# Attention's output product, the norm and the experts joined in one block, with folded gate columns

## The diff under test

The block of the output product and the call of `layer_norm` between attention and experts go. `experts` begins with the own batch in two halves of 256 tokens: output product, residual addition, centring, square, mean, Ln, Exp, multiplication. For the other seven batches nothing is normalised. The gate matrix is padded to 32 columns and multiplied by the centring matrix (`g_x`), and the transposed `W_o` is multiplied with that (`g_z`); for each batch `g_x` goes over `x` and `g_z` over the attention values, both added up in 32 rows of a PSUM tile that holds four batches. A token's values there differ from the normalised ones by a positive factor, which does not change the largest. ScalarE copies the two tiles, TensorE turns them by 8 transposes, and VectorE takes maximum and difference for each set of four batches. The weights of expert 0 and the small weights are loaded at the start of the same block, where they were loaded during the norm.

```diff
@@ -587,26 +587,6 @@
                         nc.gpsimd.tensor_tensor(prob[i % PROBS][:].rearrange("p b q -> p q b"), ex[plain_rank(n) % EXS][:],
                                                 rec[i % EXS][:].rearrange("p (q b) -> p q b", b=1).broadcast_to([P, P, B]),
                                                 ALU.mult).then_inc(prob_ready, 1)
-
-    with nc.cleanup_on_exit():
-        sb, ps, sem = places(nc, tag + "o")
-        wo, = weights("wo")
-        z_ps = [ps(f"z{u}", [P, S]) for u in range(4)]
-        z_made, z_ready = sem("z_made"), sem("z_ready")
-        with nc.Block() as block:
-            @block.tensor
-            def _(pe):
-                for b in range(B):
-                    if b >= 4:
-                        pe.wait_ge(z_ready, b - 3)
-                    nc.tensor.matmul(z_ps[b % 4][:], wo[:], m.zt[:, b * S:(b + 1) * S], start=True, stop=True).then_inc(z_made, 1)
-
-            @block.vector
-            def _(dve):
-                for b in range(B):
-                    dve.wait_ge(z_made, b + 1)
-                    nc.vector.tensor_tensor(m.zt[:, b * S:(b + 1) * S], z_ps[b % 4][:], m.xt[:, b * S:(b + 1) * S],
-                                            ALU.add).then_inc(z_ready, 1)
...
-def experts(nc, m, tag, a, weights, later, clear):
+def experts(nc, m, tag, a, weights, w_attention, later, clear):
...
+        wo, wg = w_attention("wo", "gate")
+        HALF, SETS = S // 2, B // MEMBERS
+        turned_wo, g_x, g_z = sb("turned_wo", [P, P]), sb("g_x", [P, ROWS]), sb("g_z", [P, ROWS])
+        sq, ln, rs = ([sb(f"{n}{u}", [P, HALF]) for u in range(2)] for n in ("sq", "ln", "rs"))
+        lines = [sb(f"lines{u}", [P, S]) for u in range(SETS)]
...
+        line_ps = (first_ps, second_ps)
+        l_ps = [e_ps[u][:].rearrange("p t (j r) -> p t j r", r=ROWS)[:, :, :, 0:E] for u in range(SETS)]
+        o_ps = [e_ps[u][:].rearrange("p t c -> p (t c)")[:, 0:HALF] for u in range(2)]
+        cent_ps, var_ps = ([h_ps[2 * i + u][:, 0:HALF] for u in range(2)] for i in range(2))
+        lo = lambda hf: slice(hf * HALF, (hf + 1) * HALF)
+        sets = lambda ap: ap.rearrange("p (u t j) e -> p u t j e", u=SETS, j=MEMBERS)
+        own = lambda ap: sets(ap)[:, 0, :, 0, :]
...
+                load_expert(sp, weights, a, 0)
+                weights.load(sp)
...
-                pe.wait_ge(loaded, weights.total)
-                for n in range(NT):
-                    last = nc.tensor.matmul(l_ps[:, n, :], m.xt[:, ts(n, P)], wg[:], start=True, stop=True)
-                last.then_inc(l_ready, 1)
+                def gate_lines(u):
+                    for g, of in ((g_x, m.xt), (g_z, m.zt)):
+                        for j in range(MEMBERS):
+                            b = u * MEMBERS + j
+                            if b > 0:
+                                last = nc.tensor.matmul(line_ps[u][j * ROWS:(j + 1) * ROWS, :], g[:], of[:, b * S:(b + 1) * S], start=(g is g_x),
+                                                        stop=(g is g_z), skip_group_check=True)
+                    if u > 0:
+                        last.then_inc(line_made[u], 1)
+
+                for hf in range(2):
+                    nc.tensor.matmul(o_ps[hf], wo[:], m.zt[:, lo(hf)], start=True, stop=True).then_inc(o_made, 1)
+                nc.tensor.transpose(first_ps[:, 0:P], wo[:], m.ident[:]).then_inc(wo_turned, 1)
+                nc.tensor.matmul(second_ps[:, 0:ROWS], m.center_w[:], wg[:], start=True, stop=True).then_inc(gx_made, 1)
+                for hf in range(2):
+                    pe.wait_ge(x1_ready, hf + 1)
+                    nc.tensor.matmul(cent_ps[hf], m.center_w[:], m.zt[:, lo(hf)], start=True, stop=True).then_inc(cent_made, 1)
+                pe.wait_ge(wo_ready, 1)
+                pe.wait_ge(gx_ready, 1)
+                nc.tensor.matmul(second_ps[:, ROWS:2 * ROWS], turned_wo[:], g_x[:], start=True, stop=True).then_inc(gz_made, 1)
+                for hf in range(2):
+                    pe.wait_ge(sq_ready, hf + 1)
+                    nc.tensor.matmul(var_ps[hf], m.mean_w[:], sq[hf][:], start=True, stop=True).then_inc(var_made, 1)
+                pe.wait_ge(gz_ready, 1)
+                gate_lines(1)
+                gate_lines(0)
+                pe.wait_ge(xn_ready, 2)
+                nc.tensor.matmul(line_ps[0][0:ROWS, :], wg[:], m.xt[:, 0:S], start=True, stop=True, skip_group_check=True).then_inc(line_made[0], 1)
                 up(0)
+                for u in (1, 0):
+                    pe.wait_ge(line_ready, 2 - u)
+                    for t in range(TB):
+                        last = nc.tensor.transpose(e_ps[u][:, t, :], lines[u][:, ts(t, P)], m.ident[:])
+                    last.then_inc(l_ready, 1)
...
+                        pe.wait_ge(loaded, weights.total)
                         pe.wait_ge(pick_ready, 1)
                         pe.wait_ge(count_ready, 1)
...
-                act.wait_ge(d_ready, 1)
-                nc.scalar.activation(ex[:], d[:, 0:OT, :], ACT.Exp).then_inc(ex_ready, 1)
+                for hf in range(2):
+                    act.wait_ge(cent_made, hf + 1)
+                    nc.scalar.activation(sq[hf][:], cent_ps[hf], ACT.Square).then_inc(sq_ready, 1)
+                for hf in range(2):
+                    act.wait_ge(var_made, hf + 1)
+                    nc.scalar.activation(ln[hf][:], var_ps[hf], ACT.Ln, bias=m.eps[:]).then_inc(ln_ready, 1)
+                    act.wait_ge(ln_ready, hf + 1)
+                    nc.scalar.activation(rs[hf][:], ln[hf][:], ACT.Exp, scale=-0.5).then_inc(rs_ready, 1)
+                for u in (1, 0):
+                    act.wait_ge(line_made[u], 1)
+                    nc.scalar.activation(lines[u][:], line_ps[u][:], ACT.Copy).then_inc(line_ready, 1)
+                act.wait_ge(loaded, weights.total)
...
+                        if e == 1 and c == 1:
+                            act.wait_ge(d_ready, SETS)
+                            nc.scalar.activation(ex[:], own(d[:]), ACT.Exp).then_inc(ex_ready, 1)
...
-                dve.wait_ge(l_ready, 1)
-                nc.vector.tensor_reduce(top[:], l_ps, AX.X, ALU.max).then_inc(step, 1)
-                dve.wait_ge(step, 1)
-                nc.vector.tensor_tensor(d[:], l_ps, wide(top[:], NT), ALU.subtract).then_inc(d_ready, 1)
-
-                dve.wait_ge(d_ready, 1)
+                def residual(hf):
+                    dve.wait_ge(o_made, hf + 1)
+                    nc.vector.tensor_tensor(m.zt[:, lo(hf)], o_ps[hf], m.xt[:, lo(hf)], ALU.add).then_inc(x1_ready, 1)
+
+                residual(0)
+                residual(1)
+                dve.wait_ge(wo_turned, 1)
+                nc.vector.tensor_copy(turned_wo[:], first_ps[:, 0:P]).then_inc(wo_ready, 1)
+                dve.wait_ge(gx_made, 1)
+                nc.vector.tensor_copy(g_x[:], second_ps[:, 0:ROWS]).then_inc(gx_ready, 1)
+                dve.wait_ge(gz_made, 1)
+                nc.vector.tensor_copy(g_z[:], second_ps[:, ROWS:2 * ROWS]).then_inc(gz_ready, 1)
+                for hf in range(2):
+                    dve.wait_ge(rs_ready, hf + 1)
+                    nc.vector.tensor_tensor(m.xt[:, lo(hf)], cent_ps[hf], rs[hf][:], ALU.mult).then_inc(xn_ready, 1)
+                for i, u in enumerate((1, 0)):
+                    tops = top[:].rearrange("p (u t j) -> p u t j", u=SETS, j=MEMBERS)[:, u]
+                    dve.wait_ge(l_ready, i + 1)
+                    nc.vector.tensor_reduce(tops, l_ps[u], AX.X, ALU.max).then_inc(top_ready, 1)
+                    dve.wait_ge(top_ready, i + 1)
+                    for t in range(TB):
+                        last = nc.vector.tensor_tensor(sets(d[:])[:, u, t], l_ps[u][:, t], wide(tops[:, t], MEMBERS), ALU.subtract)
+                    last.then_inc(d_ready, 1)
...
-        first_expert = Model()
-        first_expert.load = lambda sp: load_expert(sp, w_l1f, a_l1f, 0)
-        layer_norm(nc, m, "n2", ahead=(w_l1f, first_expert))
-        experts(nc, m, "l1f", a_l1f, w_l1f, (w_l2a.load, lambda sp: load_windowed(sp, windowed)),
+        experts(nc, m, "l1f", a_l1f, w_l1f, w_l1a, (w_l2a.load, lambda sp: load_windowed(sp, windowed)),
...
+    a["L1_ffn_gate"] = np.pad(a.pop("L1_ffn_wg"), ((0, 0), (0, ROWS - E)))
...
-    earlier = np.repeat((np.array(order) < core).astype(np.float32), TB)
+    earlier = np.broadcast_to((np.array(order) < core).astype(np.float32).reshape(B // MEMBERS, 1, MEMBERS), (B // MEMBERS, TB, MEMBERS)).reshape(NT)
```

More of the change, by code:

```diff
@@ L1193, in expert_weights @@
     C = FF // P
-    w = Weights(nc, tag, [("wg", [P, E], [(None, a["wg"])]), ("b2", [E, P], [(None, a["b2"])]), ("before", [P, P], [(None, a["before"])]),
+    w = Weights(nc, tag, [("b2", [E, P], [(None, a["b2"])]), ("before", [P, P], [(None, a["before"])]),
                           ("first", [P, E], [(None, a["first"])]), ("earlier", [P, NT, E], [(None, a["earlier"])]),
@@ L1216, in experts @@
         y, gates = sb("y", [P, OT, P]), sb("gates", [P, OT, E])
```

(34 more changed lines are left out.)

## The computation

```python
vals = softmax_over_batches(Q @ K.T) @ V       # layer 1 attention, 16 heads
x = layernorm(x + vals @ W_o)
...
gates = softmax(x @ wg)                        # layer 1 experts, 8 of them
expert_idx = argmax(gates); mask1 = one_hot(expert_idx)
pos = sum((cumsum(mask1, axis=0) - 1) * mask1) # over the tokens of all 8 batches
keep = pos < S // E                            # the expert still has room
y = relu(x @ w1[e] + b1[e]) @ w2[e] + b2[e]    # e = expert_idx
x = layernorm(x + y * gate_val * keep)
```

## Baseline

| what | before |
|---|---|
| time, median of 3 | 2492.63 us |
| the profiled execution's own time | 2496.17 us |
| its span (slowest core, 4) | 2494.4 us |
| spans of the 8 cores | 2467.5 to 2494.4 us |
| TensorE (PE) busy | 2133.4 us, 86% |
| VectorE (DVE) busy | 1856.1 us, 74% |
| ScalarE (ACT) busy | 1785.6 us, 72% |
| GpSimd (POOL) busy | 1338.6 us, 54% |
| mean granted TensorE clock of core 4 | 0.969 of full |

### Its profile

The page is one execution under the profiler, slowest core; times in us unless marked ns, Lnnn a source line. Parts: engine busy times, 40 slices in busy tenths (PEclk is TensorE's granted clock), DMA queues, the critical chain, the costliest instruction groups (busy, mean ns, idle before and its releaser), DMA issues. The chain is left out here.

```text
span 2494.4 us, 52660 instructions; the slowest of 8 cores (2467.5 to 2494.4 us)
## 1 busy us (share of the span) xinstructions
PE 2133.4 (86%) x18164; PEld 1387.7 (56%) x18198; DVE 1856.1 (74%) x3401; ACT 1785.6 (72%) x3822; POOL 1338.6 (54%) x945
## 2 busy tenths in 40 slices
PE   4788988889999888678888888879689899899977
PEld 1444444444444444345555555547577777777754
DVE  3677777777777777379999999942478777777755
ACT  4778988888888886357777767643477777787764
POOL 5644444545444431269999999940165454554421
PEclk8999999999999999889999999989899999999998
DMA  7999999999999996020201110013132323323210
GB/s 185 303 296 292 303 293 300 287 297 293 291 301 287 283 302 208 15 41 3 43 2 25 21 19 11 2 31 112 31 100 58 100 62 89 95 59 98 59 49 5
DMA packets 205028, 352.39 MB, mean 141 GB/s; under 512 B 27190, under 2 KB 54844, under 8 KB 203004
## 3 DMA queue, kind: packets, MB, share of 16 engines
q1 hardware_dynamic: 198124, 337.88, 46.9%
q10 hardware_dynamic: 6640, 11.15, 1.5%
HBM read 161.76 MB, written 142.87 MB: 122 GB/s over the span
## 5 line engine op out<-in xcount | busy, mean ns | idle before, releaser
L1078 DVE CUSTOM_DVE_ANT_0 l0a_ex<-l0a_ring_psum,l0a_rel 128x512 f32<-128x512 f32 x512 | 350.9, 686 | 215.4 <-PE l0a_ring_psum L894 156.1
L587 POOL TENSOR_TENSOR l1a_prob<-l1a_ex,l1a_rec 128x1024 f32<-128x1024 f32 x224 | 447.0, 2023 | 62.9 <-ACT l1a_rec L536 61.2
L1038 ACT ACTIVATE l0a_pc<-l0a_pps_psum 128x640 f32<-128x640 f32 x512 | 354.6, 694 | 96.4 <-PE l0a_pps_psum L883 93.7
L1031 ACT ACTIVATE l0a_ex<-l0a_ex,l0a_ntop 128x512 f32<-128x512 f32 x512 | 366.8, 717 | 49.9 <-DVE l0a_ntop L1078 40.9
L1085 DVE COPY l0a_et<-l0a_ring_psum 128x512 f32<-128x512 f32 x512 | 352.0, 688 | 5.6 <-PE l0a_ring_psum L901 3.1
L901 PE MATMUL l0a_ring_psum<-model_ident,l0a_ex 128*128 128x128 f32 x2048 | 315.3, 277 | 47.4 <-DVE l0a_ntop L1078 43.4
L804 POOL TENSOR_SCALAR l0a_own_k<-l0a_kk,l0a_marks 128x512 f16<-128x512 f16 x128 | 199.5, 1564 | 255.0 <-PE l0a_ring_psum L894 254.9
L522 ACT ACTIVATE l1a_ex<-l1a_s_psum 128x1024 f32<-128x1024 f32 x224 | 229.3, 1024 | 144.9 <-PE l1a_s_psum L413 144.3
L480 DVE TENSOR_REDUCE l1a_top<-l1a_s_psum 128x128 bf16<-128x1024 f32 x256 | 308.5, 1216 | 8.1 <-PE l1a_s_psum L406 8.1
L901 PEld LDWEIGHTS l0a_ring_psum<-model_ident,l0a_ex 128*128 128x128 f32 x2048 | 236.2, 142 | 116.9 <-DVE l0a_ntop L1078 61.6
L488 DVE TENSOR_REDUCE l1a_total<-l1a_ex 128x128 f32<-128x1024 f32 x224 | 271.4, 1212 | 22.4 <-ACT l1a_ex L522 22.3
(11 more groups left out here) (393 smaller groups left out, 4499.5 us busy)
## 6 DMA issues: line engine op xcount, KB each, us to landing
scratch<-l0a_pc SPq DMA_DIRECT2D x512, 272.0 KB, 5.8
l0a_rel<-scratch SPq DMA_DIRECT2D x128, 1024.0 KB, 9.0
l2fw_swapped<-l2fw_raw SPq DMA_DIRECT2D x384, 64.0 KB, 2.0
l2f_vev<-model_xt SPq DMA_DIRECT2D x96, 64.0 KB, 1.9
l2fw_wqkv<-in_L_ffn_Wqkv ACTq DMA_DIRECT2D x3, 1536.0 KB, 8.5
l1fw_w<-in_L_ffn_w SPq DMA_DIRECT2D x16, 256.0 KB, 5.9
l2f_wqkv<-in_L_ffn_Wqkv ACTq DMA_DIRECT2D x2, 1536.0 KB, 8.4
l2f_vev<-model_xt SPq DMA_DIRECT2D x144, 16.0 KB, 1.8
```

The lines of the kernel that those rows point to most:

```text
L587: nc.gpsimd.tensor_tensor(prob[i % PROBS][:].rearrange("p b q -> p q b"), ex[plain_rank(n) % EXS][:], rec[i % EXS][:].rearrange("p (q b) - ...
L1031: nc.scalar.activation(ex[g % EXS][t][:], ex[g % EXS][t][:], ACT.Exp, scale=-1.0, bias=ntop[:, g % 2, t:t + 1]).then_inc(ex_ready, 1)
L1038: nc.scalar.activation(pc[g % KEPT][:, t, :], p_ps[t % 2][:, first_col:first_col + WIN], ACT.Copy).then_inc(pc_ready, 1)
L1078: nc.vector.tensor_tensor_reduce(ex[g % EXS][t][:], ring[content_place(TB * g + t) % RING][:], rel[g % RINGS][:, t, :], 1.0, 3.0e38, ALU.a ...
```

## On the chip

The kernel now needs 1.4% less time.

| what | before | after |
|---|---|---|
| time, first comparison | 2492.58, 2492.63 and 2499.33 us | 2456.05 and 2458.34 us |
| ratio, first comparison | | 0.9856, 95% interval 0.9822 to 0.989 |
| ratio, the same kernel compared again (first experiment) | | 0.9895, interval 0.9846 to 0.9944 |
| span of the slowest core in the profiled execution | 2494.4 us | 2455.9 us |
| first layer 1 key load to first windowed product, mean of 8 cores | 734.5 us (733.5 to 735.4) | 703.9 us (703.0 to 704.7) |

What follows compares the result with a forecast made beforehand. It took a string of short stages between attention and the experts' up matmuls to bound the time there: 29 us earlier, about 4 us given back, net 25 us, 2492.6 - 25 = 2467.6, say 2468 us; range 2461 to 2475 us.

Steps and rivals of the forecast that it cites:

- the first up matmul 12.5 us after the first output product: Between attention and experts: first up matmul about 12.5 us after the first output product, 29 us earlier than before.
- The statistics of the own batch: Ahead of the gate products: about 6 us with the output product ahead, the clock low after attention's idle end.
- The gate lines: Before the up matmuls: 14 gate products overlap in four column groups, about 5 us, partly at the low clock.
- the own batch's line: After the other gate products, before the first up matmul: 0.9 us more.
- 41.4 us before, all of it replaced: First output product to first up matmul: 10.2 us products, 17.5 us norm, 13.65 us gates; all goes except own batch's share.
- 4 us given back behind the first up matmul: Behind expert 0's up matmuls: about 2 us for transposes and some 2 us of TensorE waiting for VectorE's choice.
- The 8 transposes: Behind the up matmuls of expert 0: about 2 us given back.
- the wait for VectorE's choice of experts: After the transposes: the choice begins only then and holds TensorE up for some 2 us.
- later stages follow unchanged: All stages after the changed one keep their lengths, so the net 25 us comes off the whole time.
- a lower clock in the 700 us behind the change: Thinner TensorE activity lowers the later clock; 5% longer costs 35 us, giving 2503 us; slower by over 0.3%: chance 0.01.

Runs made afterwards that it cites:

- first experiment: The changed kernel with no edit, timed again in more rounds against the kernel before: median 2461.6 us of 5 runs, ratio 0.9895.

## Afterwards

### Why the prediction was wrong in size

The change was forecast to win 25 us (2468 us, range 2461 to 2475 us) and wins 30.6 us: the stage between the loads of layer 1 attention and the first windowed product took 734.5 us before and 703.9 us after on the average of 8 cores, in two profiles of the change. The direction and the mechanism held, and terms were mis-sized: the path to the first up matmul was put at 12.5 us and took 8.5 us, and 4 us were to be given back behind it where it was 2.1 us. Together they turn 2468 us into 2462 us, which is still just inside the range. The first measured times, 2456.05 and 2458.34 us, lie another 4 to 6 us lower, by scatter between executions; timed again, the change had a median of 2461.6 us. So the time fell below the range by the mis-sized terms and by chance together.

**The main cause of the gain** is that TensorE's way from the first output product to the experts' first up matmul, on which everything waits, became 32.9 us shorter (41.4 us before, 8.5 us after). About half of it is work and waits left out. The kernel before, with output product and norm of the own batch alone and the same 64 gate instructions, reached the first up matmul 19.1 us sooner; 4.2 us of that were given back behind it at a lower granted clock, and the stage was 15.1 us shorter. The rest is mostly the form of the gate products. In that kernel they took 12.96 us, in the change 3.57 us; what stands ahead of them took 9.37 us there and 4.94 us in the change, which has one block for three (read from two timelines; the joined block was not tried alone). 19.1, 9.4 and 4.4 us add up to the 32.9 us.

Two more runs show what the form is worth. The change makes 14 products of 512 tokens by 32 columns side by side in four column groups of the array: made at the full width of 128 columns they cost 10.2 us more. And with the folded gate columns used as the moving side (120 narrow instructions in place of the lines) the kernel was 20.1 us slower than the change, so that of its 30.6 us only 10.5 us were left. So two thirds of the gain hang on the form once the columns are folded. The 15.1 us above are more than these 10.5 us because that kernel does not fold: it takes the gate values of seven batches from values that were not normalised, and so needs half the products and gives other choices of expert.

**Wrong in size: the first up matmul 12.5 us after the first output product.** It came after 8.5 us, which is 4.0 of the missing 5.6 us. Its terms (6, 5 and 0.9 us) add up to 11.9 us, so 0.6 us had no source. The statistics of the own batch had been put at 6 us, with the clock low after attention's end; the gate lines began after 4.9 us (1656.23 - 1651.29). The clock stood at half until about 1654.4 us and then at full (mean 0.68 over the stretch); what it would have cost to stay at half was not tried. The gate lines had been put at about 5 us and the own batch's line at 0.9 us more; together they took 3.6 us (1659.80 - 1656.23). That they overlap was read rightly from 16 narrow instructions of attention in 0.65 us, but the overlap was taken at three times (1.95 us over 0.65 us, lengths that count the last instruction's end in), and from start to start it is 3.9 times (3.44 us over 0.88 us); the own line took no time at all, as it ran beside the others, in the column group that the own batch leaves free in its set.

**Right: 41.4 us before, all of it replaced.** What the prediction did not see is why 13.65 us of it were there: the 64 gate instructions ran at a granted clock of 0.50 throughout, and the up matmuls behind them began at half (mean 0.82 over their 8.4 us).

**Wrong in size: 4 us given back behind the first up matmul.** It was 2.1 us between the first up matmul and those of expert 2 (17.58 us for 15.52 us). The 8 transposes took 0.87 us, not 2; the wait for VectorE's choice of experts 0.73 us, not 2. These two would have been 1.6 us. Not foreseen: the down matmuls of expert 0 took 5.12 us to the next instruction where they took 3.65 us, at a mean granted clock of 0.70 where it was 1.00, so 1.5 us were lost at the lower clock. Against that the up matmuls of experts 0 and 1 took 1.2 us less (7.14 us for 8.38 us), since now all of them run at 2.4 GHz; the ranks (the small products that give each token its place in its expert's list) took 0.2 us more. 0.87 + 0.73 + 1.47 + 0.23 - 1.24 is 2.06 us.

**Right: later stages follow unchanged.** From the up matmuls of expert 2 to the first windowed product it is 79.7 us before and 79.8 us after. The windowed layers (from their first key and query product to VectorE's last reading of one) took on average 604.7 us before, 601.1 us in the first profile of the change and 604.7 us in the second. The times first measured lie another 4 to 6 us under what 30.6 us explain, and the ratio of the second comparison was 0.9895. This rest is of the size of the scatter of layer 0 and of the windowed layers, whose ends and lengths differ by up to 25 and 22 us between the cores of one execution. On the slowest core of the first profiles, core 4, the rest lay in the windowed layers: 611.0 us before and 601.9 us after. Why they scatter was not tried.

**The rival that did not come:** a lower clock in the 700 us behind the change. Over 660 us from shortly behind the first windowed product the granted clock was 0.97 before and 0.97 after, each the mean of the 8 cores.

At the stage's start the trace of the change shows TensorE without work for 5.88 us, then a granted clock of 0.50 (from 1653.8 to 1654.3 us still), 0.90 from 1654.3 to 1655.0 us and 1.00 behind that. The Trainium skill's page "TensorE: Matmul & The Clock Gate", in Part 1, says that the half clock is the default and that activity releases it. The trace agrees there. The clock also fell during work: in the kernel with 120 narrow instructions TensorE was shown busy for 6.00 of 6 us and for 20.00 of 20 us while the clock went from 0.95 to 0.50.

Four products of 32 columns and 512 tokens took 0.88 us from start to start, against 3.44 us at full width, 3.9 times. The Trainium skill's page "TensorE: Matmul & The Clock Gate", in Part 3, gives a measured speedup of 2.38 times for three such products in column groups. No run here has three alone.

### What to carry to other kernels

Where many tokens meet few output columns, make the columns the stationary side, padded to 32, and let four batches share the array in four column groups: here four products cost what one costs (0.88 us for 3.44 us), and the granted clock was at full through them, where 64 or 120 instructions with 8 moving columns ran mostly at half. Read a long row of tiny matmuls together with the granted clock of its stretch, and that of the wide matmuls behind it, before sizing what removing it brings. And judge a 1% change by a stage that all cores show alike (here within 2 to 3 us), not by one comparison of whole times that scatter by more. Before crediting a change with what it leaves out, put that part alone into the kernel before: here it gave 15.1 of 30.6 us.

### What the runs showed of the hardware

- The clock fell while TensorE was shown busy without a break: among the instructions with 8 moving columns in the kernel with 120 of them (0.95 in the stretch from 1657 to 1663 us, then 0.50), and in the changed kernel behind the 28 instructions of the ranks, to a mean of 0.70 in the 5.2 us of the down matmuls. In the kernel before the same 28 instructions left it at 1.00. The program alone does not decide it: in the kernel before with the own batch alone normalised, the stretch from the first up matmul to those of expert 2 took 19.7 to 20.1 us on seven cores (core 2: clock 0.82 in the ranks, 0.56 in the down matmuls), and 16.5 us on core 0, where both ran at 1.00. What makes the difference was not tried.
- A product in a free column group did not wait for its turn. The own batch's line stands last of the gate products in the program, yet it started before the six instructions ahead of it (changed kernel, core 4; the other seven cores show the same order). That it could, because its group was free, is a reading. VectorE's last multiplication, which it waits for, started at 1657.67 us and took 0.43 us:

```profile
1657.98 0.61 PE L1267 MATMUL l1f_first_psum<-model_xt,l1f_g_x 128*32 128x512 f32 x3
1658.15 0.62 PE L1289 MATMUL l1f_first_psum<-model_xt,l1aw_gate 128*32 128x512 f32 x1
1658.41 0.61 PE L1267 MATMUL l1f_first_psum<-model_xt,l1f_g_x 128*32 128x512 f32 x3
1658.61 0.59 PE L1289 MATMUL l1f_first_psum<-model_xt,l1aw_gate 128*32 128x512 f32 x1
1658.84 1.03 PE L1267 MATMUL l1f_first_psum<-model_zt,l1f_g_z 128*32 128x512 f32 x6
```

- Each product in float32 is two instructions, and in the lines above those of several groups alternate: the first of each of three products at 1657.98 us, the second of each 0.43 us later, with the two of the own line 0.46 us apart between them.
